# Score carried in the eps term, a front of four transfers, and another order of its work

### What is the reference?

```python
h = (x - mean(x)) / sqrt(var(x) + 1e-5)            # first layernorm, x is 4 x 256 x 256
...
scores = softmax(v @ router_w)                      # two routes per head
masked_scores = scores * onehot(argmax(scores))
norm = 1 / count                                    # tokens so far on the same route
q_exp = rotary(silu(x @ Wq)) * masked_scores * norm
o = tril(q_exp @ k_exp.T * 8 ** -0.5) @ v           # 16 heads of 16 columns
o = (o - mean(o)) / sqrt(var(o) + 1e-5)
out = (silu(x @ Wg) * o) @ Wout
```

### What was edited?

- The front's loads are four: batch 0 alone; batch 1 with identity and the first weight tile in its rows; batch 2 with the small table; batch 3 with the second weight tile. What waited for a part now waits for its whole transfer.
- Statistics of the batches stand in another order between the normalisations, and the fill of unit 1, batch 0, takes the place of the warming matmuls behind batch 1's turns.
- The score is no longer multiplied into the queries. Its inverse squared, times the count squared and eps, is added to the variance by two more head matmuls; the values carry a constant scale. The reciprocal is taken of 1 + |tanh| in two halves, and gates are projected ahead of the values. TensorE no longer waits for the values' copies ahead of the head sums.

```diff
+FRONT = ((C * D,), (C * D, P, KD * P), (C * D, SMALL), (C * D, KD * P))
-            load(flat(x_all[:, 0, :, :]), packed("x0"), in_x[0])
-            load(ident[:, :], packed("ident"), in_ident)
-            load(flat(x_all[:, 1, :, :]), packed("x1"), in_x[1])
-            load(flat(w_x[:, 0, :, :]), packed("w_b"), in_wb)
-            load(flat(x_all[:, 2, :, :]), packed("x2"), in_x[2])
-            load(small[:, :], packed("small"), in_small)
-            load(flat(x_all[:, 3, :, :]), packed("x3"), in_x[3])
-            load(flat(w_x[:, 1, :, :]), packed("w_x1"), in_wx1)
+            for b in range(B):
+                load(front[b][:, :], packed(f"front{b}"), in_x[b])
...
-                pe.wait_ge(in_wx1 if n else in_wb, 16)
+                pe.wait_ge(in_x[3 if n else 1], 16)
...
-            pe.wait_ge(in_ident, 16)
+            pe.wait_ge(in_x[1], 16)
             transpose_h(0)
             keep_warm(WARM_START[1])
             fill(0, 0)
             keep_warm(WARM_START[2])
             transpose_h(1)
-            keep_warm(WARM_START[3])
+            fill(1, 0)
             fill(0, 1)
-            fill(1, 0)
             transpose_h(2)
             transpose_h(3)
             fill(1, 1)
...
+            project3(PS[:, 0, 0:DV], lambda kd, n: w_g[:, kd, n * P:(n + 1) * P], KD)
             project3(PS[:, 7, 0:DV], lambda kd, n: w_v[:, kd, n * P:(n + 1) * P], KD)
-            project3(PS[:, 0, 0:DV], lambda kd, n: w_g[:, kd, n * P:(n + 1) * P], KD)
-            pe.wait_ge(v_sb, B)
-            keep_warm(WARM_VALUES[0])
+            pe.wait_ge(th_ready, 1)
+            pe.wait_ge(x2_ready, 1)
...
+            pe.wait_ge(eps_over_ready, 1)
+            pe.wait_ge(g_sb, 1)
+            for vd in range(KD):
+                pe.matmul(PS[:, VAR_BANKS[vd], 0:P], heads_m[:, vd, :], eps_over[:, :], start=True, stop=False)
             for kd in range(KD):
                 pe.wait_ge(sq3_ready, kd + 1)
-                pe.matmul(PS[:, VAR_BANKS[kd], 0:P], heads_m[:, KD, :], o_sq[:, kd, :], start=True, stop=True)\
+                pe.matmul(PS[:, VAR_BANKS[kd], 0:P], heads_m[:, KD, :], o_sq[:, kd, :], start=False, stop=True)\
...
-            act.activation(th[:, :], th[:, :], ACT.Abs, scale=0.5 * float(QK) ** -0.5).then_inc(th_ready, 1)
+            act.activation(th[:, :], th[:, :], ACT.Abs).then_inc(th_ready, 1)
+            act.wait_ge(th_ready, 2)
+            act.activation(th[:, :], th[:, :], ACT.Identity, bias=one_col[:, :]).then_inc(th_ready, 1)
...
+            act.wait_ge(route, 2 + B)
+            act.activation(cnt_sq[:, :], cnt[:, :], ACT.Square, scale=2.0 * VALUE_SCALE * float(QV * EPS) ** 0.5).then_inc(cnt_sq_ready, 1)
             act.wait_ge(pr_ps, 4)
+            act.activation(g[:, :, :], PS[:, 0, 0:DV].rearrange("p (k t) -> p k t", k=KD), ACT.Silu).then_inc(g_sb, 1)
+            act.wait_ge(pr_ps, 5)
...
+            act.wait_ge(inv_ready, 2)
+            act.activation(inv_score[:, :], inv_score[:, :], ACT.Square).then_inc(inv_ready, 1)
...
+            pool.wait_ge(cnt_sq_ready, 1)
+            pool.wait_ge(inv_ready, 3)
+            pool.tensor_tensor(eps_over[:, :], cnt_sq[:, :], inv_score[:, :], ALU.mult).then_inc(eps_over_ready, 1)
             pool.wait_ge(g_sb, 1)
...
+            tile_stats(0, 0)
+            tile_stats(0, 1)
             token_stats(0)
             normalised(0)
+            tile_stats(1, 0)
+            tile_stats(1, 1)
             token_stats(1)
+            tile_stats(2, 0)
             shifted(1)
             normalised(1, (1,))
+            tile_stats(2, 1)
             token_stats(2)
+            tile_stats(3, 0)
+            tile_stats(3, 1)
             token_stats(3)
             normalised(2)
             normalised(3)
...
-            dve.wait_ge(route, 2 + B)
-            dve.reciprocal(cnt[:, OWN:], cnt[:, OWN:]).then_inc(route, 1)
+            dve.wait_ge(th_ready, 3)
+            dve.reciprocal(inv_score[:, 0:P // 2], th[:, 0:P // 2]).then_inc(inv_ready, 1)
...
-            dve.scalar_tensor_tensor(score[:, :], th[:, :], 0.5 * float(QK) ** -0.5, cnt[:, :], ALU.add, ALU.mult)\
-               .then_inc(route, 1)
...
-            dve.tensor_tensor(q[:, :], q[:, :], score[:, :], ALU.mult).then_inc(rotated, 1)
...
-            dve.wait_ge(v_sb, B)
+            dve.reciprocal(inv_score[:, P // 2:], th[:, P // 2:]).then_inc(inv_ready, 1)
             for part, cols in enumerate((slice(0, P), slice(P, NPAIR * OWN))):
+                dve.wait_ge(v_sb, B if part else 1)
                 dve.wait_ge(weights_ps, part + 1)
```

More of the change, by code:

```diff
@@ L36 @@
 EPS = 1e-5
+VALUE_SCALE = 8 ** -0.5 / 8
 QH, QK, QV = 16, 8, 16
@@ L52 @@
 UNIT_BANKS = (6, 7, 2)
-WARM_START, WARM_NORM, WARM_MASK, WARM_ROUTE, WARM_VALUES, WARM_HEADS = (11, 2, 2, 2), 7, 2, 6, (1, 4), (1, 2)
+WARM_START, WARM_NORM, WARM_MASK, WARM_ROUTE, WARM_VALUES, WARM_HEADS = (11, 2, 2), 7, 2, 6, (1, 4), (1, 2)
 PAIR_AT = [sum(B - d for d in range(lag)) for lag in range(B)]
 NPAIR = sum(B - d for d in range(B))
-LOADS = (("x0", C * D), ("ident", P), ("x1", C * D), ("w_b", KD * P), ("x2", C * D), ("small", SMALL), ("x3", C * D),
-         ("w_x1", KD * P), ("w_x", (MX - 2) * KD * P), ("w_dt", KD * H), ("decay_masks", NDECAY * OWN), ("w_z", KD * HID), ("w_v", KD * DV),
+FRONT = ((C * D,), (C * D, P, KD * P), (C * D, SMALL), (C * D, KD * P))
+LOADS = (("front0", sum(FRONT[0])), ("front1", sum(FRONT[1])), ("front2", sum(FRONT[2])), ("front3", sum(FRONT[3])), ("w_x", (MX - 2) * KD * P), ("w_dt", KD * H), ("decay_masks", NDECAY * OWN), ("w_z", KD * HID), ("w_v", KD * DV),
          ("rows", H + 2 * DV), ("cb_masks", (NS + 1) * P), ("x_own", D), ("w_out", MZ * D), ("ctxT", E * KD * D),
@@ L113, in decoder_layer, with w_x @@
         PS = ctx.enter_context(nc.psum_tensor("PS", [P, 8, 512], F32))
-        x_all, x_own = sb("x_all", B, C, D), sb("x_own", D)
-        w_dt, w_x, w_z = sb("w_dt", KD, H), sb("w_x", MX, KD, P), sb("w_z", KD, HID)
-        small, rows = sb("small", SMALL), sb("rows", H + 2 * DV)
+        front = [sb(f"front{b}", sum(widths)) for b, widths in enumerate(FRONT)]
+        x_past = [front[b][:, 0:C * D].rearrange("p (c d) -> p c d", d=D) for b in range(B)]
+        ident, small = front[1][:, C * D:C * D + P], front[2][:, C * D:]
+        x_own = sb("x_own", D)
+        w_dt, w_rest, w_z = sb("w_dt", KD, H), sb("w_rest", MX - 2, KD, P), sb("w_z", KD, HID)
+        w_front = [front[b][:, -KD * P:].rearrange("p (k n) -> p k n", n=P) for b in (1, 3)]
+        rows = sb("rows", H + 2 * DV)
+        def w_x(at, kd):
+            return w_front[at][:, kd, :] if at < 2 else w_rest[:, at - 2, kd, :]
         w_out = sb("w_out_sb", MZ, D)
-        ident, decay_m, cb_m = sb("ident_sb", P), sb("decay_m", NDECAY, OWN), sb("cb_m", NS + 1, P)
+        decay_m, cb_m = sb("decay_m", NDECAY, OWN), sb("cb_m", NS + 1, P)
         ids, experts_w = sb("ids_sb", P, dt=I32), sb("experts_w", E, KD, D)
@@ L167, in decoder_layer @@
         acc3, xc3 = sb("acc3", KD, B, OWN), sb("xc3", KD, P)
-        th, ind, eq, cnt, score = sb("th", P), sb("ind", P), sb("eq", NPAIR, OWN), sb("cnt", P), sb("score", P)
+        th, ind, eq, cnt, inv_score = sb("th", P), sb("ind", P), sb("eq", NPAIR, OWN), sb("cnt", P), \
+            sb("inv_score", P)
+        cnt_sq, eps_over = z[:, 0:P], z[:, P:2 * P]
         q_act, q_parts, k_parts = sb("q_act", 2, P), sb("q_parts", 2, B, OWN), sb("k_parts", 2, B, OWN)
@@ L173, in decoder_layer @@
         og = sb("og", KD, P)
+        cnt_sq_ready, eps_over_ready, inv_ready = sem("cnt_sq_ready"), sem("eps_over_ready"), sem("inv_ready")
         in_x = [sem(f"in_x{b}") for b in range(B)]
         cb_rows_ps, cb_rows_sb = sem("cb_rows_ps"), sem("cb_rows_sb")
-        in_wx1, var_logs = sem("in_wx1"), sem("var_logs")
+        var_logs = sem("var_logs")
         before_own_set, hT_own_ready = sem("before_own_set"), sem("hT_own_ready")
-        in_ident, in_dt, in_wb, in_wx, in_small, in_rows, in_decay, in_z, in_cbm, in_own, in_out, in_experts, in_w3, in_heads, in_last = sems(
-            "in_ident in_dt in_wb in_wx in_small in_rows in_decay in_z in_cbm in_own in_out in_experts in_w3 in_heads in_last")
+        in_dt, in_wx, in_rows, in_decay, in_z, in_cbm, in_own, in_out, in_experts, in_w3, in_heads, in_last = sems(
+            "in_dt in_wx in_rows in_decay in_z in_cbm in_own in_out in_experts in_w3 in_heads in_last")
         pool_const, stats, var_ready, rstd_ready, shift_ready, hT_ps, hT_sb = sems(
@@ L270, in packed @@
                 return t["packed"][at:at + P * width].rearrange("(p n) -> p n", p=P)
-            load(flat(x_all[:, 0, :, :]), packed("x0"), in_x[0])
-            load(ident[:, :], packed("ident"), in_ident)
-            load(flat(x_all[:, 1, :, :]), packed("x1"), in_x[1])
-            load(flat(w_x[:, 0, :, :]), packed("w_b"), in_wb)
-            load(flat(x_all[:, 2, :, :]), packed("x2"), in_x[2])
-            load(small[:, :], packed("small"), in_small)
```

(59 more changed lines are left out.)

### What did one profiled run look like?

The page is one execution under the profiler, slowest core; times in us unless marked ns, Lnnn a source line. Parts: engine busy times, 40 slices in busy tenths (PEclk is TensorE's granted clock), DMA queues, the critical chain, the costliest instruction groups (busy, mean ns, idle before and its releaser), DMA issues.

```text
span 80.9 us, 1460 instructions; the slowest of 8 cores (79.7 to 80.9 us)
## 1 busy us (share of the span) xinstructions
PE 72.0 (89%) x518; PEld 52.9 (65%) x518; DVE 57.1 (71%) x146; ACT 44.3 (55%) x104; POOL 34.8 (43%) x57
## 2 busy tenths in 40 slices
PE   3998889999999999999999996985999989997660
PEld 3987777396565555644455554874998979976520
DVE  1264888969999996999999988356264365978140
ACT  6024477398559999672495644626125285491610
POOL 2001011198587559999999979900000000500400
PEclk9999999999889999999999999999999999999998
DMA  0969999999982000000000000000000000000001
GB/s 2 249 158 278 260 353 310 298 332 320 358 320 101 0 4 0 0 0 0 0 0 0 0 0 12 0 0 0 0 0 0 0 0 8 0 0 0 0 0 65
DMA packets 3463, 6.93 MB, mean 86 GB/s; under 512 B 512, under 2 KB 1664, under 8 KB 3328
## 3 DMA queue, kind: packets, MB, share of 16 engines
q1 hardware_dynamic: 3456, 6.84, 27.6%
HBM read 6.71 MB, written 0.13 MB: 85 GB/s over the span
## 4 chain that ended last, share of the span: by engine, by line
PE 68%; DVE 9%; ACT 8%; DMA 6%; issue 3%; SPq 1%; DVEq 0%; ACTq 0%
PE PS L379 14%; PE PS L452 7%; DMA x_all<-in_packed 6%; PE PS L469 5%; PE PS L558 5%; PE PS L564 4%; PE PS L579 4%; PE PS L367 4%; PE PS L358 3%; PE PS L320 2%; PE PS L531 2%; PE PS L348 2%; PE PS L491 2%; PE PS L310 2%; PE PS L391 2%
## 5 line engine op out<-in xcount | busy, mean ns | idle before, releaser
L990 DVE SCALAR_TENSOR_TENSOR xc<-PS,small,xc 128x446 f32<-128x446 f32 (+2 forms) x30 | 19.0, 673 | 1.3 <-ACT xc L621 0.9
L348 PE MATMUL PS<-before_own 128*128 128x128 f32 x90 | 14.0, 307 | 1.4 <-DVE before_own L938 1.3
L348 PEld LDWEIGHTS PS<-before_own 128*128 128x128 f32 x90 | 13.1, 221 | 1.7 <-DVE before_own L938 1.3
L379 PE MATMUL PS<-hT,w_x 128*128 128x448 f32 x32 | 13.8, 558 | 0.0
L379 PEld LDWEIGHTS PS<-hT,w_x 128*128 128x128 f32 x32 | 5.7, 194 | 4.1 <-issue 3.6
L675 ACT ACTIVATE xc<-xc 128x448 f32<-128x448 f32 x10 | 5.5, 576 | 4.7 <-DVE xc L990 4.7
L926 POOL TENSOR_TENSOR q_parts<-q_act,small 128x256 f32<-128x256 f32 x1 | 0.6, 619 | 16.7 <-ACT q_act L795 16.7
L621 ACT ACTIVATE xc<-PS,small 128x448 f32<-128x448 f32 x10 | 6.3, 627 | 1.9 <-PE PS L379 1.4
L827 POOL COPY hT_own<-hT 128x64 f32<-128x64 f32 x4 | 1.0, 238 | 12.4 <-ACT hT L634 12.4
L890 POOL TENSOR_TENSOR src<-xsd,ex_slot 128x512 f32<-128x512 f32 x6 | 6.3, 1079 | 0.0
L469 PEld LDWEIGHTS PS<-ident_sb,xc 128*128 128x128 f32 (+1 forms) x32 | 3.6, 133 | 3.4 <-issue 3.0
(11 more groups left out here) (183 smaller groups left out, 143.5 us busy)
## 6 DMA issues: line engine op xcount, KB each, us to landing
x_all<-in_packed SPq DMA_DIRECT2D x4, 256.0 KB, 5.7
experts_w<-in_packed SPq DMA_DIRECT2D x1, 1024.0 KB, 11.7
w_x<-in_packed SPq DMA_DIRECT2D x1, 512.0 KB, 7.0
w_z<-in_packed SPq DMA_DIRECT2D x1, 512.0 KB, 7.6
w_out_sb<-in_packed SPq DMA_DIRECT2D x1, 512.0 KB, 9.1
w_qk<-in_packed SPq DMA_DIRECT2D x1, 512.0 KB, 11.7
cb_m<-in_packed SPq DMA_DIRECT2D x1, 448.0 KB, 9.0
rows<-in_packed SPq DMA_DIRECT2D x1, 288.0 KB, 8.2
```

Of the source, the lines that this page charges most:

```text
L348: pe.matmul(PS[:, bank, 0:P], before_own[:, :], before_own[:, :], start=True, stop=True)
L379: mm = pe.matmul(unit_psum(n), w_x[:, M_AT[m], kd, :], hT[:, kd, 2 * pair:2 * pair + 2, 0:PAST], start=(kd == 0), stop=(kd == KD - 1))
L990: dve.scalar_tensor_tensor(mine[:, :, tap:], unit_psum(n)[:, :, 0:PAST - tap], conv_w[:, m, HALO - tap:TAPS - tap], mine[:, :, tap:], ALU. ...
```

### What were the times without the change?

| what | us |
|---|---|
| time, median of 3 runs (range) | 82.36 (82.22 to 82.47) |
| profiled execution, its own time | 82.64 |
| its span, slowest core (all cores) | 80.9 (79.7 to 80.9) |
| TensorE, VectorE, ScalarE, GpSimd busy | 72.0, 57.1, 44.3, 34.8 |
| share of TensorE in the chain that ended last | 68% |
| x of batch 1, identity: from issue to landing | 5.2 (in the chain of waits), 2.8 |
| VectorE in the tail: reciprocal of the counts, score, queries times score | 0.75, 0.43, 0.28 |
| ScalarE in the tail: four copies of the values | 0.89 |

### Faster or slower?

Run time went down by 1.1%.

The kernel takes 81.46 us (median of 6 runs, 81.29 to 81.76) where the kernel before takes 82.30 (6 runs, 82.07 to 83.0) on the same chip: ratio 0.9889, 95% interval 0.9848 to 0.993, which is 0.58 to 1.25 us. All ratios leave out executions over 1.5% above the kernel's fastest.

A forecast was written before the change was run, and what follows sets the result against it. The prediction took TensorE to run almost without a gap between the program's two ends, where the change acts. It summed 82.36 - 0.3 (front) - 0.6 (tail) to about 81.5 us, range 80.7 to 82.5.

The forecast's parts named there:

- 0.3 (front): Start of the program: later first transposes against an earlier fill and statistics in VectorE's waits, net gain about 0.3 us.
- 0.6 (tail): End of the program: head sums, before at 72.00, could start near 71.4; gain about 0.6 us.
- What held the head sums: Tail: head sums at 72.00 stand behind the values' copies and a warming matmul; first product starts at 71.56.
- A size that missed in the tail: Tail: products ready near 71.1, last projections allow head sums near 71.4; gain about 0.6 us.
- The eps branch: Tail: the eps term falls beside ScalarE's table load, off the path; no separate size given.
- The first turns behind the merged transfer: Front: the merged transfer lands at 6.2 to 6.8, starting the first transposes about 0.4 us late.
- The fill moved forward: Front: one fill instead of two stands behind batch 1's copy; of 1.75 us for both, 0.88 leaves that place.
- Statistics in VectorE's waits: Front: statistics also move into VectorE's waits, counted in the net 0.3 us without a size of their own.
- The middle passes times on: Between front and tail: TensorE runs almost without a gap, so the front's gain should mostly reach the end.
- The forecast of slower: Front: merged transfer lands at 7.5 or later, first transposes slip 1.4 us, front loses 1.1 us: 82.9 us; slower: 0.09.

### Why was the prediction right or wrong?

The forecast was 81.5 us as 82.36 - 0.3 (front) - 0.6 (tail); measured were 81.46 against 82.30. That the total agrees so closely is partly luck: in the tail 0.48 us came where 0.6 were forecast, 0.18 that the forecast lacked came on top, and the front's 0.3 was not found.

**Main cause: VectorE's products reach the head sums 0.48 us sooner.** With the tail's change alone and the front as before, the kernel took 81.49 against 82.28 us (ratio 0.9901). On every core about 0.48 us go between the turns (transposes) of the third layernorm and the head sums (the matmuls that add up the products of queries and keys over each head), and 0.18 between head sums and end. On all eight cores of both kernels the head sums start 0.14 to 0.15 us behind the end of the first product. VectorE's chain from its first reciprocal in the tail to that product fell from 2.64 to 2.09 us and starts 0.06 later behind the turns.

**What held the head sums: two things at once.** The prediction named TensorE's wait for the copies of the values with a warming matmul, and VectorE's chain to the products, and counted on both falling. The chain of waits before the change shows only the first. Dropping that wait alone gave 1.0005 and not a hundredth between the third turns and the head sums: on the clock of the profile before, the first product ended at 71.85, which with the 0.15 us up to TensorE's start makes 72.00, and the warming matmul ended at 71.98. So the shorter VectorE chain (reciprocal of 64 columns at 0.55 us in place of 96 at 0.75, no score, no multiplication by it) was needed. The dropped wait was needed too: with it the head sums would have stayed at 72.00 in the old order of projections, and in the new one the values' copies end 0.82 us after the head sums start. That half is argued from the profiles, not run.

**A size that missed in the tail: 0.48 where 0.6 was forecast.** The prediction had the products ready near 71.1 and took the start, near 71.4, from the end of the last projections. On the clock of the profile before (0.43 us later than the one after, by the third turns) the products ended at 71.36, the projections at 71.40 and the head sums started at 71.51. The durations that it named would even have given 70.89 (71.85 - 0.75 + 0.5 - 0.43 - 0.28). Of these 0.96 us 0.55 came. The score stood between two steps of the keys; with it gone the second still starts 0.40 us behind the first, before 0.64, so 0.24 of its 0.43 are saved. And the three products of keys by the route mask take 0.69 us in place of 0.49. GpSimd's addition into the queries now runs in the same time; that it is the cause was not tested.

**A term that the prediction lacked: 0.18 us from two Ln.** The eps went from the bias of the Ln into a matmul, and each Ln fell from 0.37 and 0.35 to 0.28 and 0.26 us; they stand one after the other ahead of the last product. The Trainium skill, ScalarE: Activation LUTs, What ACT_TABLE_LOAD costs, says that each operand that points to a column adds about 93 ns to an ACTIVATE; the traces agree with 0.09 us. The added plus-one on the tanh has such a bias too and takes 0.40 us where the Abs before it takes 0.31. It is not off the path: it ends at 68.81 and the reciprocal that needs it starts at 68.84, while VectorE's counts end at 68.74.

**The eps branch stays off the path, as said.** Its matmuls end 0.70 us before the squares arrive. It runs beside ScalarE's table load of 1.28 us. The Trainium skill gives about 1283 ns for that load in the same section; the trace agrees.

**The step that failed: the front's gain of 0.3 us.** With the front's change alone the ratio was 0.9989 (0.9963 to 1.0014), which is 0.09 us faster, with 0.3 at the very edge of the interval. The 0.3 was not worked out from its parts: 0.88 less 0.4 is 0.48, before any gain from the statistics. The parts:
- The first turns behind the merged transfer: forecast about 0.4 us late, measured 0.39 in this pair of profiles (6.11 to 6.50); with the nine transfers of before the median stands at 6.11 to 6.21 in five profiles, with the four at 6.28 to 6.56 in three. The identity, which by itself landed 2.8 us after its issue, now comes with 448 KB.
- The fill moved forward (matmuls on batch 0 put ahead of those that need ScalarE's copy of batch 1): forecast to take 0.88 us from behind that copy. It gave 0.26 between batch 1's turns and the step sizes, the first matmuls that need all batches (4.83 to 4.57 in the medians). The turns of batch 2 then wait for their normalisation (0.45 us at 12.24), which stands behind ScalarE's copy of batch 1. This term was mis-sized by 0.6 us, more than the whole gain forecast for the front. Done alone, with nine transfers, it showed no gain (0.9999): one core then waited 1.16 us for the second weight tile.
- Statistics in VectorE's waits: forecast as a gain. With the order of statistics and fills changed alone the kernel was not faster (1.0016) and batch 1's turns came 0.50 us later (9.46 against 8.96; other profiles with the order of before have up to 9.21), since batch 2's statistics stand ahead of batch 1's shift and hold it until batch 2 lands (1.44 us on one core, the deviation ready 1.00 us before the shift). In the whole change it still shows on the slowest core: the deviation is ready at 8.54, the shift starts at 8.82, behind statistics that waited 0.69 us.

**The middle passes times on, as said**: from the step sizes to the third turns 50.77 us before and 50.73 after in the medians.

**The forecast of slower** needed a landing at 7.5 us or later and a front that loses 1.1 us. The latest first turns in the profile after stood at 6.92, and no core took more than 80.0 us in its 6 executions. But such landings do come: in a profile of the kernel before with the transfers merged alone, one core waited for its transfer until 7.47, and that execution took 84.08 us. With the four transfers and the tail of before, 9 of 24 executions had a core at 81.9 us or more, with the kernel before on the same chip none of 29 (at most 81.0). Whether the changed kernel would show them in more executions, and what delays the landing, stays open. The Trainium skill, DMA: Bandwidth & Descriptors, Bandwidth, advises to batch transfers, calling those under 64 KB dominated by descriptors; its figures there are for transfers issued from GpSimd. Of the nine transfers here, issued by SyncE, only the small table (21 KB) is under that size. Merging them alone gave 1.0021 (0.9998 to 1.0044), so here a gain of the time from it is not seen; what is merged is also waited for as a whole.

Of the 0.84 us in the medians 0.66 are shown step by step in the tail. The rest, up to about 0.2 us, lies inside the interval, and how much of it is the front's stays open.

### What carries over to other kernels?

Where a chain of waits names one releaser, look for the second that ends at almost the same time, and count what it takes from one engine's end to the other's start (0.15 us here): here dropping the named wait alone was worth nothing, and the gain came once the engine beside it was shortened as well. VectorE took its instructions in the order written here (it stood 1.44 us at batch 2's statistics with batch 1's deviation ready), so an instruction moved forward into a gap must not wait for a later arrival than what stands behind it. A constant that sits in the bias of an instruction on the path can be moved into a sum that waits anyway.

### What did the hardware show unexpectedly?

On two of the eight cores of the profile before, the stretch from the step sizes to the gate projection took 12.37 and 12.39 us where the others took 11.78, with a granted clock of 0.83 and 0.84 in 20 to 24 us. In every half microsecond from 21 to 24 it stood at 0.81 on both, which is neither of its two levels (1.2 and 2.4 GHz). TensorE was busy without a gap there on all cores, and both had full clock in the 6 us ahead; the other two of the four cores of that die kept 1.00 from 20.5 to 24. Why it fell stays open. Between VectorE's end of the product and TensorE's first matmul on it stood 0.14 or 0.15 us on every core of five profiles. The Ln on 128 x 128 lost 0.09 us with its bias column; no run changed the bias alone. Reciprocals took 0.75 us for 96 columns and 0.55 for 64, far more per column than the additions beside them (0.28 us for 128).
